# The embedding's matmuls of a graph layer in tiles of 64 by 64, even and odd panels in a bank each

**Profiler page.** The page is one execution under the profiler, slowest core; times in us unless marked ns, Lnnn a source line. Parts: engine busy times, 40 slices in busy tenths (PEclk is TensorE's granted clock), DMA queues, the critical chain, the costliest instruction groups (busy, mean ns, idle before and its releaser), DMA issues.

```text
span 388.1 us, 15536 instructions
## 1 busy us (share of the span) xinstructions
PE 376.2 (97%) x7126; PEld 251.1 (65%) x7126; DVE 269.8 (70%) x276; ACT 104.1 (27%) x255; POOL 88.7 (23%) x100
## 2 busy tenths in 40 slices
PE   8989999999999999999999999999999999999991
PEld 7868766556666666666666666666666666566781
DVE  5998544665647494948567593948576494999976
ACT  2122210401250270143016102601520170025342
POOL 2300030303059311304030402213040304030432
PEclk9999999999999999999999999999999999999996
DMA  7999999999994989899898989898998989500004
GB/s 221 332 360 365 386 386 386 387 386 386 385 387 165 312 269 332 279 314 296 299 317 272 334 262 339 270 328 250 329 319 263 347 254 353 183 2 3 3 3 137
DMA packets 64503, 108.68 MB, mean 280 GB/s; under 512 B 5419, under 2 KB 18348, under 8 KB 64438
## 3 DMA queue, kind: packets, MB, share of 16 engines
q1 hardware_dynamic: 64128, 107.53, 81.3%
q10 hardware_dynamic: 310, 0.15, 0.1%
HBM read 106.35 MB, written 1.31 MB: 277 GB/s over the span
## 4 chain that ended last, share of the span: by engine, by line
PE 86%; SPq 8%; DMA 3%; DVE 2%; issue 0%; ACT 0%
PE psum L839 44%; PE psum L793 41%; SPq L354 7%; DMA ring<-in_adj_dram 3%; PE psum L857 1%; SPq L314 1%; PE psum L867 0%; DVE turned L694 0%; DVE x_all L700 0%; DVE x_all L713 0%; DVE h_sums L732 0%; SPq L301 0%; DVE y_rep L704 0%; ACT turned L512 0%; DVE y_rep L669 0%
## 5 line engine op out<-in xcount | busy, mean ns | idle before, releaser
L628 DVE STREAM_TRANSPOSE turned<-ring 128x1280 f32<-128x1280 f32 (+1 forms) x138 | 198.5, 1498 | 64.3 <-PE psum L839 63.2
L793 PE MATMUL psum<-ring,e_all 128*64 128x256 f32 (+2 forms) x1760 | 179.0, 361 | 0.6 <-DMA ring<-in_adj_dram 0.4
L793 PEld LDWEIGHTS psum<-ring,e_all 128*64 128x64 f32 x1760 | 119.0, 137 | 61.6 <-issue 11.5
L839 PE MATMUL psum<-turned,y_rep 32*64 32x320 f32 (+1 forms) x4416 | 157.4, 433 | 1.2 <-ACT y_rep L460 1.2
L839 PEld LDWEIGHTS psum<-turned,y_rep 32*64 32x64 f32 x4416 | 96.2, 132 | 57.8 <-issue 8.0
L405 POOL TENSOR_TENSOR h_sums<-h_new,h_sums 128x320 f32<-128x320 f32 (+1 forms) x72 | 61.4, 885 | 271.2 <-ACT h_new L473 271.2
L460 ACT COPY y_rep<-y_own 32x256 f32<-32x256 f32 (+2 forms) x152 | 59.5, 391 | 90.6 <-DVE y_own L638 88.8
L473 ACT COPY h_new<-psum 128x320 f32<-128x320 f32 (+1 forms) x72 | 29.3, 434 | 158.5 <-PE psum L839 139.2
L638 DVE STREAM_TRANSPOSE y_own<-psum 128x256 f32<-128x256 f32 (+2 forms) x11 | 4.6, 422 | 41.7 <-PE psum L793 41.7
L628 DVE STREAM_TRANSPOSE ring<-ring 128x1024 f32<-128x1024 f32 (+1 forms) x22 | 28.3, 1353 | 0.1
L839 PE MATMUL psum<-ring,y_rep 32*64 32x256 f32 (+1 forms) x704 | 22.5, 404 | 0.0
(11 more groups left out here) (57 smaller groups left out, 76.3 us busy)
## 6 DMA issues: line engine op xcount, KB each, us to landing
ring<-in_adj_dram SPq DMA_DIRECT2D x240, 256.0 KB, 4.0
ring<-in_adj_dram SPq DMA_DIRECT2D x40, 512.0 KB, 10.9
ring<-in_adj_dram SPq DMA_DIRECT2D x10, 1024.0 KB, 14.0
ring<-in_adj_dram SPq DMA_DIRECT2D x10, 640.0 KB, 10.7
ring<-in_adj_dram SPq DMA_DIRECT2D x10, 384.0 KB, 7.2
x_all<-in_x_dram SPq DMA_DIRECT2D x5, 256.0 KB, 5.1
out_dram<-x_all SPq DMA_DIRECT2D x2, 384.0 KB, 3.3
out_dram<-x_all SPq DMA_DIRECT2D x2, 256.0 KB, 2.3
```

What stands on the lines that cost most here:

```text
L628: nc.vector.transpose(slot(b, k).rearrange("p (m t i) -> p t m i", i=Q, m=GA), of.rearrange("p t (m j) -> p t m j", j=Q)).then_inc(t_ready, 1)
L793: mm = pe.matmul(y_ps(b)[D * c:D * (c + 1), 0:cols], e_all[:, t * D:(t + 1) * D], panels(b)[:, t, cols * c:cols * (c + 1)], start=(t == 0) ...
L839: mm = pe.matmul(h_ps(b, chunk)[g][D * h:D * (h + 1), 0:cols], y_rep[b % 2][rows, m * D:(m + 1) * D], by_half[rows, i, h], start=(m == 0 a ...
```

**Old kernel.**

| what | value |
|---|---|
| median of 3 runs | 390.21 us |
| profiled execution, its span | 389.85 us, 388.1 us |
| TensorE matmul busy | 376.2 us, 97% of the span, 7126 records |
| VectorE busy | 269.8 us, 70% |
| embedding's matmuls, L779 | 40 records, 6.5 us busy, mean 321 ns |
| granted TensorE clock, mean of the span | 0.992 |

**Computes.**

```python
u = par_u[0] * par_u[1] * (diag_u[:, None] * ego_u @ W_u) + ego_u      # rows 0 to 2047 of x
i = par_i[0] * par_i[1] * (diag_i[:, None] * ego_i @ W_i) + ego_i      # the 3072 others
e = concatenate([u, i])
h = adj @ (adj.T @ e)
out = layernorm(h) * ln_gamma + ln_beta + x
return layernorm(x + out)                                              # without gamma and beta
```

**Patch.**

`embed` multiplies each pair of panels in four matmuls of 64 by 64 where it made one of 128 by 128: z picks the panel of the pair (rows 64 z of the turned x and of the weight), c picks the half of the panel's 128 rows. The zero blocks of `w2` are no longer read by it. The results of even panels (z = 0) go to one PSUM bank and those of odd panels (z = 1) to the next, so each of the two buffers `xw_ps` is now two banks, 256 columns used in each: banks 2 and 3, and banks 5 and 6, where they were bank 2 and bank 3. `add_e` reads them through a view that puts the panels back in order.

```diff
-        xw_ps = [bank[2], bank[3]]
+        xw_ps = [psum[:, 512 * b:512 * (b + 2)].rearrange("p (z c) -> p z c", z=2) for b in (2, 5)]
...
+        def by_pair(ap):
+            return ap.rearrange("p (i z d) -> p i z d", z=2, d=D)
+
+        def on_pairs(ap):
+
+            n = ap.shape[1]
+            return ap.rearrange("p (i z d) -> p i z d", z=2, d=1).to_broadcast([P, n // 2, 2, D])
...
-                nc.vector.tensor_tensor(by_panel(e_tmp[k % 2]), by_panel(xw_ps[k % 2][:, :]),
-                                        on_rows(row_scale[:, k * BATCH:(k + 1) * BATCH]), ALU.mult).then_inc(e_scaled, 1)
+                xw = xw_ps[k % 2][:, :, 0:BATCH // 2 * D].rearrange("p z (i d) -> p i z d", d=D)
+                nc.vector.tensor_tensor(by_pair(e_tmp[k % 2]), xw, on_pairs(row_scale[:, k * BATCH:(k + 1) * BATCH]),
+                                        ALU.mult).then_inc(e_scaled, 1)
...
-                    at = slice(j * P, (j + 1) * P)
-                    mm = pe.matmul(xw_ps[k % 2][:, at], xt_sb[k % 2][:, at], w2[:, g * P:(g + 1) * P], start=True, stop=True)
+                    for z in range(2):
+                        of = slice(D * z, D * (z + 1))
+                        for c in range(2):
+                            at = j * P + D * c
+                            mm = pe.matmul(xw_ps[k % 2][D * c:D * (c + 1), z, j * D:(j + 1) * D], xt_sb[k % 2][of, at:at + D],
+                                           w2[of, g * P + D * z:g * P + D * (z + 1)], start=True, stop=True)
```

**Forecast.** The prediction took early loads of adj to bound TensorE until 42.66 us, and TensorE's own work from there to the tail. It summed 390.2 us plus 0 to 0.5 us, forecasting 390.3 us, range 389.5 to 391.3.

**Outcome.** The edit hardly moved the run time (+0.3%).

The changed kernel takes 391.63 us (median of 20 runs, 390.58 to 395.10) against 390.41 us before (20 runs, 389.63 to 391.85): ratio 1.003, 95% interval 1.0019 to 1.0041. It is slower by 1.2 us, a small loss that the interval sets apart from no change, and 391.63 us is 0.3 us above the highest time of the forecast. The profiled execution took 391.70 us, 1.85 us more than that of before.

What follows compares the result with a forecast made beforehand.

Steps and rivals of the forecast that it cites:

- the change stays within 0.5%: Whole kernel: time within 0.5% of before, chance 0.92; faster by more 0.02, slower by more 0.06.
- a loss could only come from what the new records hold TensorE for: First 19 us: five batches cost TensorE at most +0.5 us; a loss beyond 0.4 us of slack is not absorbed.
- a batch, 1.00 us before, would take 0.8 to 1.1 us: Embedding on TensorE: 32 records a batch, 1.1 us at 35 ns each, 0.8 us at 25 ns.
- The sum: Whole kernel: 390.2 us plus 0 to 0.5 us, with no change the likeliest.
- a gain would be absorbed by the early loads of adj: TensorE up to 42.66 us: third block's piece of adj ends there regardless, so a gain is under 0.1 us.
- an earlier y would be used at once: Early stage: TensorE waits only 1.2 us for the first y, so an earlier y is used without delay.
- what the records cost is how fast they follow each other on TensorE: Embedding batches: cost set by spacing of short records, nearer 35 ns than 125 ns each.
- The strongest way to the slower side: Embedding: records at 61 ns, a batch 1.95 us, kernel 394.5 us; slower by over 0.5% had chance 0.06 in all.

**Why the prediction of no change was wrong.**

The forecast was 390.3 us, in a range of 389.5 to 391.3; the kernel took 391.63 us, 1.2 us more than before (ratio 1.003). That the change stays within 0.5% was right; that a loss could only come from what the new records hold TensorE for was not.

The main cause: the change adds 120 matmul records, each with its weight load, to the first 19 us, and TensorE then runs out of instructions. They come in packets of 16 KB, one for 124 to 127 matmul records. In this stretch, with the DMA engines filled by adj, about 6.7 us pass from the end of one such stall to the end of the next. TensorE stood idle for 1.71, 1.94 and 0.64 us for that; a packet of instructions had begun 2.5 to 2.7 us before each stall ended. The first h product came 0.9 us later and took 1.4 us longer up to what follows it, the product of block 1 came 2.3 us later, and the profiled execution ended 1.85 us later (1.2 us between the medians).

What shows it: the stalls go by counts of records. In the changed kernel they come after 218, 342 and 469 records. With the embedding left alone and block 0's matmuls split, in a kernel with none of the new tiles or banks, stalls of 0.72 and 0.62 us came after 342 and 469. With twice the records in the embedding they moved to other places of the program, after 220, 346, 471 and 597 records, and the kernel took 398.88 us. With the new tiles in only two of the five batches, 48 records more, no stall was left in block 0; the time was 391.02 us, ratio 1.0013 (0.9996 to 1.0030), which by itself does not tell it from the whole change.

That the packets come late because adj fills the queues is supported, not settled. With fewer loads of adj under way the two stalls in block 0 fell from 3.65 to 0.38 us, in an execution whose clock was lower from 8 to 14 us; the kernels with and without the change took 395.08 and 395.03 us, both slower for late adj, with intervals too wide to exclude the loss. In the kernel before with the same limit, where adj held 28.7% of the engines' time from 20 to 22 us, the packet began at 21.8 us as TensorE passed record 218; with the queues full it began 2.1 to 4.1 us after.

Point by point:

- That a batch, 1.00 us before, would take 0.8 to 1.1 us. Mis-sized on the safe side: it took 0.62 us, 19 ns a record. The sum had TensorE move by between -1.0 and +0.5 us; the five batches gave back 2.2 us (5.95 us before, 3.79 us after, from the start of each group to the start of the next).
- That a gain would be absorbed by the early loads of adj. Right, where nothing else interfered: with two batches changed TensorE began loads 4 to 9 of block 0 0.7 us earlier (17.71 us, 18.39 before), then waited 2.0 us for adj, 0.4 before, and met the same load of block 2 at 42.77 us, 42.66 before.
- That an earlier y would be used at once. Wrong: in the kernel before VectorE took the first y at 24.05 us although TensorE had ended block 0 at 22.57, since it was turning block 0. This slack of 1.5 us also made the loss smaller than the stalls.
- That what the records cost is how fast they follow each other on TensorE. This is the step that failed: the sum put the supply of instructions at nothing, without a reason, and the stalls for it were 1.71, 1.94 and 0.64 us. The profile of the kernel before had the sizes: the instruction queue moved 0.92 MB in 56 packets, 16 KB each, and in the trace the packets of this stage began 6.5 to 9 us apart. 120 records are nearly one packet more before block 0 ends, and the faster batches bring TensorE to the end of each packet sooner.
- The strongest way to the slower side, records of 61 ns and 394.5 us, did not occur: the records took 19 ns, and the loss that came was of another kind.

The Trainium skill, page "Runtime: NRT & Kernel Launch", section "Instruction fetch mechanics", says that an engine's instructions are refilled in 16 KiB blocks of 256 instructions by the sequencer's own DMA queue, and that crossing a block is "mostly hidden". The trace agrees on the block (16 KB a packet, 124 to 127 matmul records and as many weight loads between stalls). It does not agree that it is hidden here: 1.94 us at one crossing, and the measurement decides.

What stays open: how much of the 1.2 us between the medians comes from the clock in the first 20 us, of which each kernel has one trace. With 64-row tiles of 128 columns the clock stood at 1.2 GHz from 8 to 21 us and that kernel took 394.72 us; whether the tiles caused that was not tried further, and two of its runs, of 395.4 and 396.6 us, had mean clocks of 0.993 and 0.992, so what they lost is not known. In the two traces that are compared, before and after, four transposes of x fall from 1.1 us to 0.6 to 0.8 us at about 10 us in both, so the 1.85 us between them are not of this kind.

**What to carry to other kernels.**

Splitting a matmul into smaller tiles saves array time and spends instructions. Before doing it in a stretch where loads fill the DMA queues, count matmul records between the packets of the instruction queue: here a packet served some 125 records and, between stalls, came about every 6.7 us, and where TensorE was done with its records sooner it stood until the next ones came. Idle time without a releaser in the middle of a group that has no wait, at equal counts of records, is what that looks like.

**What the runs showed of the hardware that was not expected.**

- A record of 64 by 64 with 64 columns followed the last after 19 ns, with 32 columns after 18 ns; one of 128 rows by 64 with 48 columns took 32 ns, where 96 columns took 44. The Trainium skill, page "TensorE: Matmul & The Clock Gate", section "Part 1: The HAM clock gate (the "warmup" mystery)", says that starts of matmuls never come closer than about 25 ns, however few the columns. In four tiles the traces do not agree: 0.62 us for 32 records.
- From the moment that TensorE passed record 218 to the start of the next packet of instructions it took 4.1, 2.9 and 2.1 us in three kernels with the queues full of adj, 2.5 us in the changed kernel with fewer loads under way, and nothing in the kernel before with fewer loads, where adj held 28.7% of the engines' time.
- The granted clock fell to 1.2 GHz in the first 20 us with TensorE's rows at 13.00 us busy of 13.00: 8 to 21 us at 0.50 in the kernel with 64-row tiles of 128 columns, where four transposes took 1.11 us against 0.66 us earlier in the same execution. What made it fall is not known.
